# GNN block with four edge passes: the table of segment maxima is built one pass later, and the first four turns of the dense pass are issued from GpSimd inside the last scatter pass

**Profiler page.** The page is one execution under the profiler, slowest core; times in us unless marked ns, Lnnn a source line. Parts: engine busy times, 40 slices in busy tenths (PEclk is TensorE's granted clock), DMA queues, the critical chain, the costliest instruction groups (busy, mean ns, idle before and its releaser), DMA issues.

```text
span 2792.6 us, 37682 instructions
## 1 busy us (share of the span) xinstructions
PE 2109.6 (76%) x9950; PEld 1350.5 (48%) x9950; DVE 1974.8 (71%) x8053; ACT 1547.1 (55%) x4384; POOL 1498.4 (54%) x1307
## 2 busy tenths in 40 slices
PE   4888868303777876565526878389999999999997
PEld 2444434102444443564523444156666666666664
DVE  7999978203665664553425777279999999999996
ACT  3766612001443443232213455189999999999995
POOL 6775035567787776777867887522222222223221
PEclk9999989656998988787767999699999999999997
DMA  6676447634998734686332333479999999999993
GB/s 191 189 208 185 120 115 167 76 27 80 146 144 131 115 59 84 163 192 131 51 37 55 53 53 52 88 187 220 227 216 222 222 222 220 220 220 223 219 217 69
DMA packets 424751, 406.05 MB, mean 145 GB/s; under 512 B 36198, under 2 KB 311385, under 8 KB 424537
## 3 DMA queue, kind: packets, MB, share of 16 engines
q0 software_dynamic: 119136, 142.89, 34.2%
q1 hardware_dynamic: 305401, 260.74, 32.9%
HBM read 195.77 MB, written 182.04 MB: 135 GB/s over the span
## 4 chain that ended last, share of the span: by engine, by line
PE 40%; POOL 28%; issue 15%; DMA 10%; DVE 6%; ACT 2%; POOLq 0%; DVEq 0%; ACTq 0%
PE pb L999 8%; PE pb L851 5%; PE pb L1032 5%; POOL sum_weighted L561 4%; POOL sum_mean L561 4%; POOL rows_val L573 4%; POOL sum_edge_mlp L561 4%; PE pb L1048 4%; PE pb L858 3%; PE pb L840 3%; PE pb L1073 3%; PE pb L1075 3%; POOL area L573 3%; PE pb L995 2%; POOL sum_attention L561 2%
## 5 line engine op out<-in xcount | busy, mean ns | idle before, releaser
L793 ACT ACTIVATE rows_dst<-rows_src,rows_val 128x128 f32<-128x128 f32 x1176 | 472.6, 488 | 1.6 <-DVE rows_val L1500 1.6
L615 POOL DMA_DIRECT2D rows_src<-sum_attention x98 | 86.8, 896 | 583.1 <-DMA rows_src<-in_x 521.0
L638 ACT ACTIVATE sd<-mv,eps 128x4 f32<-128x4 f32 (+1 forms) x125 | 37.1, 297 | 452.4 <-DVE mv L1096 452.4
L1429 DVE BATCH_NORM_STATS2 rows_val<-rows_src 128x6 f32<-128x128 f32 x1176 | 236.4, 277 | 45.4 <-DMA rows_src<-sum_attention 45.2
L835 PE MATMUL pb<-ident,wA 128*128 128x128 f32 x400 | 72.8, 312 | 234.0 <-DVE wA L1363 103.5
L561 POOL DMA_INDIRECT sum_attention<-rows_val,idxO x100 | 159.8, 1598 | 124.5 <-DMA sum_attention<-rows_val,idxO 82.3
L1032 PE MATMUL pb<-ident,rows_dst 128*128 128x128 f32 x1176 | 178.9, 275 | 47.2 <-ACT rows_dst L793 43.4
L635 ACT ACTIVATE rows_dst<-pb 128x512 f32<-128x512 f32 x271 | 158.8, 586 | 99.2 <-PE pb L851 97.0
L939 PE MATMUL pb<-area 128*128 128x396 bf16 x300 | 64.9, 340 | 181.7 <-DVE pb L1320 173.6
L561 POOL DMA_INDIRECT sum_edge_mlp<-rows_dst,idxO x100 | 162.3, 1623 | 45.0 <-issue 29.2
L561 POOL DMA_INDIRECT sum_weighted<-rows_val,idxO x100 | 159.6, 1596 | 49.8 <-issue 26.8
(11 more groups left out here) (239 smaller groups left out, 6471.1 us busy)
## 6 DMA issues: line engine op xcount, KB each, us to landing
sum_weighted<-zeros SPq DMA_DIRECT2D x18, 1430.0 KB
rows_src<-sum_weighted SPq DMA_DIRECT2D x98, 260.0 KB, 5.9
sum_attention<-bo_b SPq DMA_DIRECT2D x18, 1408.0 KB
sum_edge_mlp<-zeros SPq DMA_DIRECT2D x18, 1408.0 KB, 7.5
sum_mean<-zeros SPq DMA_DIRECT2D x18, 1408.0 KB
rows_src<-in_x SPq DMA_DIRECT2D x98, 256.0 KB, 5.9
rows_val<-sum_edge_mlp SPq DMA_DIRECT2D x98, 256.0 KB, 6.0
rows_src<-sum_attention POOLq DMA_DIRECT2D x98, 256.0 KB, 4.2
```

Source lines behind the costliest of these rows:

```text
L793: ins = act.activation(o[:, u, :], i[:, u, :], func, scale=m[:, 2, t:t + 1], bias=m[:, 3, t:t + 1])
L1429: ins = v.bn_stats(st16[g][:, tile0 + u, :], tiles[:, u, 0:C])
```

**Timings so far.**

| what | us |
|---|---|
| median of the timed runs | 2797.86 |
| the profiled execution's own time | 2794.31 |
| its span | 2792.6 |

**Task.**

```python
h = relu(layernorm(x)); x = x + attention(h)      # edge scores, softmax over edges, scatter to row
h = relu(layernorm(x)); x = x + edge_mlp(h)       # edge MLP, segment_sum to dst, node MLP
h = relu(layernorm(x)); x = x + weighted(h)       # weights below, then a node MLP
h = relu(layernorm(x)); x = x + mean_layer(h)     # segment mean of the source rows

# attention
scores = einsum(q[row], k[col]) / sqrt(HD) + edge_weight + mean(x[col] - x[row]) @ Wd.T + bd
attn   = softmax(scores, axis=0)
out    = zeros.at[row].add(v[col] * attn) @ Wo.T + bo

# the weights of the third layer
m     = segment_max(edge_weight, dst)             # the table that the change moves
w     = exp(edge_weight - m[dst]) / segment_sum(...)[dst]
```

**Change tried.** The one-hot rows, the scaling, the table matmuls and the running maximum leave `p0` and go into `l0`, two turns behind the group that is scattered. The maxima of each group (`ml`) and its marks of first rows (`new_row`) are kept for all groups in between. `l0` is now a pipeline: TensorE issues, in each turn, the table of group t-2, the output product of group t-1 and the selection product of group t. The split of the table into three bf16 parts comes at the end of `l0`, and GpSimd and TensorE wait for it ahead of `l1`. One scrap tile moves, as the table is now live where it was. In `l3`, GpSimd issues one turn of the dense pass after the scatter of each of the groups 20 to 23, and the wait for the last scatter ahead of its dense pass is gone.

```diff
-        sm = phase_sems("sm", "hmax allmax shifted exp hsum allsum tabled")
-        l0 = phase_sems("l0", "", "kfree oidx msgs sel mT mTs y ysb scat", 1)
+        p0 = phase_sems("p0", "rs kvq copied prod scored", "kfree var sd xn xT hT", 2, "gs gd")
+        sm = phase_sems("sm", "hmax allmax shifted exp hsum allsum")
+        l0 = phase_sems("l0", "oh oh16s f1 ohvs tab tabmax tabled", "kfree oidx msgs sel mT mTs y ysb scat", 1)
         wx = phase_sems("wx", "shifted exp")
...
 
+            hold(l0["tabled"], 1)
+
             def gather_one(ph, name, g, u, buf, width, table_ap, idx):
                 if u == 0 and g >= 2:
...
             PO = LF + 2
-            slots(pool_slot, NG - 1 + PO)
+            pool_slots = NG + PO
+            begun = 0
+
+            def pool_slot_of(k):
+                pool_slot(lambda lag: Group(k - lag, (k - lag) % R, (k - lag) // 4, (k - lag) // R) if 0 <= k - lag < NG else None,
+                          None)
+
+            for ph, zero, one_in, per, target, sums, width, first, gaps in (
+                    (l1, s_zero[1], gather1, 2 * U, S1, RD, C, 4, 21), (l2, s_zero[2], gather2, U, S2, RV, AW, 9, 19),
+                    (l3, s_zero[3], gather3, U, S3, RD, C, 10, 18)):
+                done = 0
+                for g in range(-1, G):
+                    if g >= 0:
+                        if ph is l1:
+                            hold(*l1.due("oidx", g + 1))
+                        scatter(ph, g, target, sums, width)
+                        if ph is l3 and g >= G - LATE and g < G - 1:
+                            pool_slot_of(begun)
+                            begun += 1
+                    goal = min(per * G, per * first + per * (G - first) * (g + 1) // gaps)
+                    for k in range(done, goal):
+                        one_in(k)
+                    done = goal
+                    if g < 0:
+                        hold(zero, 16 * FILLS)
+                assert done == per * G
+                if ph is not l3:
+                    hold(*ph.due("scat", 64 * G))
+
+            for k in range(begun, pool_slots):
+                pool_slot_of(k)
 
...
             def act_p0(at):
                 a, b, d = at(0), at(1), at(2)
-
-                def scaled(g, u):
-                    if g is not None:
-                        act.wait_ge(*p0.due("f1", U * g + u + 1))
-                        act.activation(ohv[:, u % 2, :], f1[:, u % 2, :], ACT.Copy, scale=ml[:, g % 2, u:u + 1])                            .then_inc(p0["ohvs"], 1)
 
                 def copies(u):
                     if d is None:
...
 
-            for g in range(G):
-                act.wait_ge(*l0.due("mT", g + 1))
-                cp(hTA[:, :, :], bank(0)).then_inc(l0["mTs"], 1)
-                put_y(l0, g, RV, 1)
+            def act_l0(at):
+                a, b, t = at(0), at(1), at(TLAG)
+
+                def scaled(u):
+                    if t is not None:
+                        act.wait_ge(l0["f1"], U * t + u + 1)
+                        act.activation(ohv[:, u % 2, :], f1[:, u % 2, :], ACT.Copy, scale=col_of(ml, t, u))\
+                            .then_inc(l0["ohvs"], 1)
+
+                if (d := at(2)) is not None:
+                    put_y(l0, d, RV, 1)
+                scaled(0)
+                scaled(1)
+                if t is not None:
+                    act.wait_ge(l0["oh"], t + 1)
+                    act.activation(oh16, oh, ACT.Copy, scale=ABSENT).then_inc(l0["oh16s"], 1)
+                if b is not None:
+                    act.wait_ge(*l0.due("mT", b + 1))
+                    cp(hTA[:, :, :], bank(0)).then_inc(l0["mTs"], 1)
+                scaled(2)
+                scaled(3)
+
+            in_slots(act_l0, 2)
...
+            def pe_l0(at):
+                a, b, t = at(0), at(1), at(TLAG)
+                if t is not None:
+                    for u in range(U):
+                        i = U * t + u
+                        if u == 0:
+                            pe.wait_ge(l0["oh16s"], t + 1)
+                        pe.wait_ge(l0["ohvs"], i + 1)
+                        if i >= 2:
+                            pe.wait_ge(l0["tabmax"], i - 1)
+                        o = pb[:, 6 + u % 2, 0:TF]
+                        pe.matmul(o, ones16[0:1, :], far_row, start=True, stop=False)
+                        pe.matmul(o, oh16[:, u, :], f1[:, u % 2, :], start=False, stop=False)
+                        pe.matmul(o, oh[:, u, :], ohv[:, u % 2, :], start=False, stop=True).then_inc(l0["tab"], 1)
+                if b is not None:
+                    pe.wait_ge(*l0.due("mTs", b + 1))
+                    if b > 0:
+                        pe.wait_ge(*l0.due("ysb", b))
+                    per_tile(1, hTA, wo[:, :]).then_inc(l0["y"], 1)
+                if a is not None:
+                    pe.wait_ge(*l0.due("msgs", a + 1))
+                    pe.wait_ge(*l0.due("sel", a + 1))
+                    over_group(0, rows_at(RV, a)).then_inc(l0["mT"], 1)
+
+            in_slots(pe_l0, 2)
+
+            pe.wait_ge(l0["tabled"], 1)
...
                     v.sem_inc(p0["kfree"], 1)
-                    v.tensor_reduce(out=ml[:, a % 2, :], in_=masked, axis=AX.X, op=ALU.max)
-                    c(ts(fr[:, :], rk[:, :], 0.0, None, ALU.is_equal))
-                table_max(b, 2)
-                one_hot(a, 0)
+                    v.tensor_reduce(out=cols(ml, a), in_=masked, axis=AX.X, op=ALU.max)
+                    c(ts(cols(new_row, a), rk[:, :], 0.0, None, ALU.is_equal))
                 product(3)
                 if d is not None:
...
-            v.wait_ge(*p0.due("tabmax", U * G))
-            for k in range(3):
-                c(v.tensor_copy(tparts[:, k, :], table))
-                if k < 2:
-                    c(tt(table, table, tparts[:, k, :], ALU.subtract))
-            v.sem_inc(sm["tabled"], 1)
...
+            def dve_l0(at):
+                a, t = at(0), at(TLAG)
+
+                def one_hot(u):
+                    if t is not None:
+                        ts(f1[:, u % 2, :], iota_f, col_of(keyf, t, u), None, ALU.is_equal).then_inc(l0["f1"], 1)
+
+                def table_max(u):
+                    if t is not None:
+                        i = U * t + u
+                        v.wait_ge(l0["tab"], i + 1)
+                        if i > 0:
+                            v.wait_ge(l0["tabmax"], i)
+                        tt(table, pb[:, 6 + u % 2, 0:TF], table, ALU.max).then_inc(l0["tabmax"], 1)
+
+                one_hot(0)
+                one_hot(1)
+                if t is not None:
+                    for u in range(U):
+                        ins = ts(oh[:, u, :], iota_f[:, 0:P], col_of(keyp, t, u), col_of(new_row, t, u),
+                                 ALU.is_equal, ALU.mult)
+                    ins.then_inc(l0["oh"], 1)
+                if a is not None:
+                    val = rows_at(RV, a).rearrange("p u (h d) -> p u h d", d=HD)
+                    tt(val, val, scores[:, U * a:U * a + U, :].unsqueeze(3).broadcast_to([P, U, H, HD]), ALU.mult)\
+                        .then_inc(l0["msgs"], 1)
+                    v.wait_ge(*keys_due(l0, a, 1))
+                    rows_out(c, l0, a, keyS, offS, junk)
+                table_max(0)
+                one_hot(2)
+                table_max(1)
+                one_hot(3)
+                table_max(2)
+                if a is not None:
+                    if a > 0:
+                        v.wait_ge(*l0.due("mT", a))
+                    select(l0, a, keyS)
+                table_max(3)
+
+            in_slots(dve_l0, 2)
+
+            v.wait_ge(l0["tabmax"], U * G)
+            for k in range(3):
+                c(v.tensor_copy(tparts[:, k, :], table))
+                if k < 2:
+                    c(tt(table, table, tparts[:, k, :], ALU.subtract))
+            v.sem_inc(l0["tabled"], 1)
```

More of the change, by code:

```diff
@@ L146, in build_gnn @@
         fr = sb("fr", [P, U])
-        ml = sb("ml", [P, 2, U])
+        ml = sb("ml", [P, CH])
+        new_row = sb("new_row", [P, CH])
         sq = sb("sq", [P, U])
@@ L190, in build_gnn @@
         flat = lambda t: t[:, :, :].rearrange("p u c -> p (u c)")
-        junk = [flat(wA)[:, 0:P // 2].bitcast(bf16), cut(ar_tab, 2 * P, dt=bf16),
+        junk = [flat(wA)[:, 0:P // 2].bitcast(bf16), flat(wB)[:, 0:P].bitcast(bf16),
                 flat(wA)[:, P // 2:2 * P].bitcast(bf16), flat(wA)[:, 2 * P:4 * P].bitcast(bf16)]
@@ L260, in phase_sems @@
             return p
-        p0 = phase_sems("p0", "rs kvq copied prod scored oh oh16s f1 ohvs tab tabmax", "kfree var sd xn xT hT", 2, "gs gd")
-        sm = phase_sems("sm", "hmax allmax shifted exp hsum allsum tabled")
-        l0 = phase_sems("l0", "", "kfree oidx msgs sel mT mTs y ysb scat", 1)
+        p0 = phase_sems("p0", "rs kvq copied prod scored", "kfree var sd xn xT hT", 2, "gs gd")
+        sm = phase_sems("sm", "hmax allmax shifted exp hsum allsum")
```

(22 more changed lines are left out.)

**Forecast.** The prediction took VectorE to bound the score pass, then GpSimd's gathers once the table moved. Its terms, 63 - 10 + 12 = 65 us saved, gave 2733 us; it forecast 2735 us, range 2715 to 2762.

**Outcome.** Change in run time: -3.0%.

The changed kernel takes 2716.98 us (median of four runs, 2712.55 to 2718.74) against 2797.93 us of the kernel before in the same comparison: a ratio of 0.9704, 95% interval 0.9686 to 0.9722, or 81 us less. The profiled execution of after took 2718.74 us, the slowest of its four; its span is 2717.0 us against 2792.6, 75.6 us less. What follows splits these 75.6 us.

What follows compares the result with a forecast made beforehand.

Steps and rivals of the forecast that it cites:

- The main cause: Score pass: VectorE binds it, and without the table it ends near 292 instead of 355, 63 us saved.
- The 6.9 us a group: Score pass: VectorE work left per group once the table's 5.5 of about 12.4 us is gone.
- The next bound: Score pass: GpSimd's gathers, already running without a wait, set the pace at 10 us a group.
- The 28 us: Score pass: time from the last gather to the end of the pass, near 292.
- The step that was mis-sized: `l0`: table work under the scatters gives 10 us back; last table groups and split come after the last scatter.
- a turn of 11.3 us: `l0`: VectorE's 10.1 us plus waits for two table buffers, just above the scatters' 10.8.
- The early turns: End of `l3`: four dense turns between scatters, 16 us earlier less 4 for scatters queued behind added transfers, 12 saved.
- the fifth turn: End of `l3`: GpSimd's fifth dense turn starts as the last scatter is issued; estimated 16 us earlier.
- The way to the other side: `l0`: table-buffer hand-overs do not overlap, a turn takes 14 us, 25 turns cost 80 more, 2803 us; chance of slower 0.02.

**Why the prediction was right, and where it was off.**

**The main cause.** VectorE bound the score pass, and taking the table of maxima off it is what made the kernel faster. It was busy 67.6 of every 70 us there before and 51.9 after, and the softmax begins at 295.4 us instead of 356.7: 61.3 us of the 75.6 by which the spans differ. The table move alone gave 2727.67 us against 2795.99, and with only VectorE's part of the table work put back into the score pass the softmax began at 349.8 again (one run, 2771.64 us). The prediction had 63 us for this. It took 355 for the end of the pass before, where the softmax begins at 356.7, so the same working from the row would have given 65. The 6.9 us a group that it left to VectorE came to 7.6 (51.9 / 70 of 10.2), still less than the gathers take.

**The next bound was named rightly.** The forecast said that the gathers of GpSimd, which already ran without a wait, would set the pace at 10 us a group, and that the pass would end 28 us after the last of them. They took (82.9 + 25.3) / 83 = 1.30 us each for one half and (75.6 + 24.4) / 80 = 1.25 for the other, or 10.2 us a group, with the DMA share up from 0.68 to 0.80, and VectorE's maxima came 27.4 us after the last. VectorE, which had not waited for gathered rows at all between 60 and 270 us, now waits 14.8 us for them there. The 28 us were stated without a row that gives them, so that they came out so close is partly luck.

**The step that was mis-sized: the table work in the first scatter pass.** The forecast gave 10 us back there, from a turn of 11.3 us that would be longer than the scatters' own pace of 10.8, and from last table groups and a split that would come after the last scatter. The turn is 10.55 us, the split was done before the last scatter was issued, and from the first scatter to the first gather behind the pass it takes 268.7 us against 270.8 before: 2 us gained. With the table work left out altogether the same stretch took 271.2 us and the kernel 2714.75 against 2716.98 us. The work is free there because VectorE had been idle behind a chain of scatters: in the kernel before it was done with its part of the pass at 506.6 us and was busy for 0.35 us from 516 to 649, when the last scatter landed. Now the split of the table ended at 577.2 us, and the last scatter landed at 583.7.

The pass has two limits that come to the same length. With the table work the turn of 10.55 us sets the pace, and GpSimd waits 3.37 us a group for ScalarE's copy; without it each group waits for the landing of the one before, about 12 us a group at first and 9.6 later. Had the scatters gone at 9.6 us all along, a turn of 10.55 would have cost some 24 us (an estimate: 25 groups of 0.95 us).

The turn came out too long because mean durations were summed. Consecutive VectorE instructions overlap in the trace, as these rows of the kernel before show (timeline of VectorE in the score pass):

```profile
200.24 0.57 DVE L1203 TENSOR_TENSOR area<-pb,area 128x396 f32<-128x396 f32 x1
200.73 0.42 DVE L1190 TENSOR_SCALAR area<-area,keyf 128x396 bf16<-128x396 f32 x1
201.06 0.30 DVE L1195 TENSOR_TENSOR sel<-pb,sel 128x144 f32<-128x144 f32 x1
...
202.29 1.11 DVE L1209 TENSOR_SCALAR area<-area,keyp,fr 128x128 f32<-128x128 f32 x4
203.32 0.42 DVE L1190 TENSOR_SCALAR area<-area,keyf 128x396 bf16<-128x396 f32 x1
```

From start to start a maximum costs 0.49 us, a one-hot row of 396 columns 0.33 and four of 128 together 1.03: 4 x (0.49 + 0.33) + 1.03 = 4.3 us a group, where the means gave 5.5. In the changed first scatter pass VectorE is busy 59.7 of 70 us, 9.0 us of a turn of 10.55, where the forecast had 10.1 of 11.3. The Trainium skill gives in "Vector Engine (DVE) Microarchitecture Reference" (section "Measured stream behaviour on trn2") 1.0417 ns a column plus about 75 ns an instruction after queue overlap. By that page a maximum over 396 columns would be an estimated 0.49 us. The trace agrees with 0.49 for the maximum and is lower, 0.33, for the one-hot row with its bf16 output; here the measured 0.33 counts.

**The early turns.** The forecast was 16 us from them less 4 us for scatters that queue behind the added transfers, 12 us in all. In the traces the last five scatter groups cost 2.6 us more and the rest of the span 15.6 less, 13 in all. Taken away from the changed kernel they cost 10.7 us (2727.67 against 2716.98); added alone to the kernel before they gave 17.4 (2778.60 against 2795.99). So the total was right within the noise, though neither the 16 nor the 4 had been worked out from rows, and one step of it missed: the fifth turn was to start as the last scatter was issued, at 1741.7 us, and started at 1749.6. The early turns do not keep their whole lead: the first hidden sum goes out at 1722.1 us instead of 1814.8, 92.7 earlier, but the third at 1750.2 instead of 1828.4, 78.2 earlier. Turns in between scatters go at the scatters' pace (9.7 us, after 13.4 for the first), and the fifth turn waits for rows whose load SyncE issues only when the last scatter has landed (timelines of ScalarE and of SyncE in the changed kernel):

```profile
1731.44 3.18 ACT L816 ACTIVATE rows_dst<-rows_src,rows_val 128x128 f32<-128x128 f32 x8
...
1745.66 0.32 SPq L502 DMA_DIRECT2D rows_src<-sum_mean  x1
1746.10 0.36 SPq L477 DMA_DIRECT2D rows_src<-in_x  x1
```

The Trainium skill says in "Perfetto Trace Analysis" (section "Tensor Engine Instruction (MATMUL, LD_WEIGHTS)") that VectorE, ScalarE and GpSimd are strict FIFO. The trace agrees for GpSimd: ScalarE had written the third hidden rows by 1734.6 us, and their sum went out at 1750.2, behind the last scatters and the fifth attention sum, which stand ahead of it in the program; that attention sum had waited 5.9 us for its rows of `x`.

**The way to the other side** that the forecast named was a turn of 14 us in the first scatter pass, because the handovers of the two table buffers would not overlap. They do wait (VectorE waited 27.2 us for TensorE's table product in 240 us of the pass), yet the turn stayed at 10.55.

**The sum.** The forecast of 2735 us was 18 too high, and 2717 lies only 2 us inside its range of 2715 to 2762. Its terms, 63 - 10 + 12 = 65 us, gave 2733, so 2 of the 18 lie between the sum and the forecast. The spans differ by 75.6 us: against the terms, the first scatter pass gave 12 us more, the softmax 2 and the early turns 1, while the score pass gave 2 less and the passes between took back 3, for which the forecast had nothing. Another 5 are the spread of runs: the medians differ by 81 us, the two profiled executions by 75.6.

**What to carry to other kernels.**

Move work from the engine that binds one pass to a pass in which that engine idles behind a chain of transfers, even if the turn there doubles: what counts is whether the new turn stays within the pace of the chain. Here it went from 5.5 to 10.55 us under scatters that averaged 10.8, and cost nothing; under scatters at 9.6 us it would not have fitted. Size such a turn from starts to starts, not from mean durations. When a queue is handed work early, look for the next engine that waits in program order: here it was SyncE, one turn later.

**What I had not expected of the hardware.**

- The score pass got shorter at a lower granted clock of TensorE. It had 1.00 in 130:200 before, with TensorE busy 59.2 of 70 us, and 0.74 after, with 55.4 busy of less work. Of the two levels, 2.4 GHz was thus not granted throughout any more. It cost nothing visible there, since the gathers set the pace; behind the last gather the clock was 0.67 (270:310), and what that adds to the 27.4 us until the softmax no run tells. With VectorE's work put back alone the clock was 0.74 too and VectorE set the pace.
- The first ten groups of scatters of the first scatter pass took 11.5 us each on average in the kernel before (from 379.2 to 494.3; the first four starts are 379.2, 392.2, 404.2 and 416.3) and 9.6 later, when keys and zero fills were no longer moved beside them (one group between, from 504.4 to 522.7, took 18.3). Spread by the longer turn, the changed kernel's first four began at 315.9, 325.8, 336.0 and 345.9, 10 us apart, at 109 GB/s (310:380) instead of 169 (380:450 before). SyncE's loads of keys and its fills follow VectorE's groups: its fills of 1408 KB went out every 11 us before (382.6, 393.9, 404.9) and every 21 us after (323.9, 345.0, 366.2). That the other transfers slow the scatters fits this, but no run took them away, so it stays open.
